# One attention loop: weighted sums six chunks behind the scores, 512-key rooms, three query buffers

**Profiler page.** How to read it: one execution, slowest core, us unless ns; L and a number is a source line. 1 busy time by engine, 2 the same in 40 slices (tenths; PEclk the granted TensorE clock), 3 DMA queues, 4 the chain that set the end, 5 groups by cost and what they waited for, 6 DMA issues and landing times.

```text
span 1152.7 us, 18587 instructions
## 1 busy us (share of the span) xinstructions
PE 1108.0 (96%) x5856; PEld 570.0 (49%) x5856; DVE 822.2 (71%) x1004; ACT 710.3 (62%) x1273; POOL 826.4 (72%) x261
## 2 busy tenths in 40 slices
PE   6999799999999999999999999999999999888995
PEld 5984444444444444444445444444444444226884
DVE  6989676868686867676868685868686767327875
ACT  4540466666666666666666666666666666654664
POOL 1342387979797979797978888888888888552443
PEclk9995699999999999999999999999999999989999
DMA  4130101010101010101010101010101010007541
GB/s 144 58 126 1 28 1 29 1 29 1 29 1 29 0 28 0 29 0 28 0 29 0 28 0 29 0 28 0 29 0 28 1 29 1 1 17 216 166 132 55
DMA packets 36461, 38.89 MB, mean 34 GB/s; under 512 B 5040, under 2 KB 22064, under 8 KB 36400
## 3 DMA queue, kind: packets, MB, share of 16 engines
q1 hardware_dynamic: 36400, 38.23, 11.5%
HBM read 12.78 MB, written 4.19 MB: 15 GB/s over the span
## 4 chain that ended last, share of the span: by engine, by line
PE 87%; DVE 4%; issue 4%; POOL 2%; ACT 1%; DMA 1%; SPq 0%; POOLq 0%; DVEq 0%; ACTq 0%
PE s_ps L886 26%; PE o_ps L895 21%; PE mx_ps L830 20%; PE mx_ps L812 9%; PE den_ps L906 8%; DVE max_part L650 3%; PE s_ps L802 1%; POOL chunk_sum L305 1%; PE mx_ps L886 1%; POOL o_t L478 1%; PE o_ps L802 1%; DMA x_in<-x 1%; POOL chunk_sum L300 0%; ACT probs L579 0%; DMA q_op<-neg_t 0%
## 5 line engine op out<-in xcount | busy, mean ns | idle before, releaser
L650 DVE TENSOR_REDUCE max_part<-mx_ps 128x1 f32<-128x1024 f32 x502 | 589.5, 1218 | 214.2 <-PE mx_ps L830 214.0
L585 ACT ACTIVATE probs<-s_ps 128x512 f32<-128x512 f32 x960 | 544.2, 597 | 283.3 <-PE s_ps L886 257.9
L300 POOL TENSOR_TENSOR chunk_sum<-probs 128x2048 f32<-128x2048 f32 x93 | 426.4, 4585 | 184.5 <-ACT probs L585 112.5
L886 PE MATMUL s_ps<-q_op,k_op 98*128 98x512 f32 x980 | 388.9, 438 | 9.3 <-ACT probs L579 5.2
L830 PE MATMUL mx_ps<-k_op,q_op 96*128 96x512 f32 x1004 | 321.0, 415 | 1.4 <-DVE rot_b L692 0.8
L886 PEld LDWEIGHTS s_ps<-q_op,k_op 98*128 98x128 f32 x980 | 174.0, 190 | 295.6 <-ACT probs L585 254.7
L305 POOL TENSOR_TENSOR chunk_sum<-chunk_sum,probs 128x2048 f32<-128x2048 f32 x62 | 284.6, 4591 | 9.0 <-POOL chunk_sum L300 7.1
L895 PE MATMUL o_ps<-probs,v_sb 128*32 128x512 f32 x2048 | 270.6, 606 | 1.4 <-ACT o_sb L551 1.2
L830 PEld LDWEIGHTS mx_ps<-k_op,q_op 96*128 96x128 f32 x1004 | 190.5, 196 | 65.5 <-DVE max_part L650 29.4
L906 PE MATMUL den_ps<-chunk_sum,ones 128*32 128x512 f32 x768 | 102.9, 609 | 2.4 <-POOL chunk_sum L305 2.4
L895 PEld LDWEIGHTS o_ps<-probs,v_sb 128*32 128x32 f32 x2048 | 41.2, 108 | 96.8 <-issue 61.6
(11 more groups left out here) (80 smaller groups left out, 742.3 us busy)
## 6 DMA issues: line engine op xcount, KB each, us to landing
q_op<-q_hi SPq DMA_DIRECT2D x128, 64.0 KB, 2.0
x_in<-x SPq DMA_DIRECT2D x16, 256.0 KB, 2.6
q_op<-q_lo SPq DMA_DIRECT2D x64, 64.0 KB, 2.0
att_t<-q_hi SPq DMA_DIRECT2D x16, 256.0 KB, 3.3
att_t<-q_lo SPq DMA_DIRECT2D x16, 256.0 KB, 3.4
xe_in<-x SPq DMA_DIRECT2D x16, 256.0 KB, 2.8
out<-o_t SPq DMA_DIRECT2D x16, 256.0 KB, 2.4
wqkv<-w_qkv_t SPq DMA_DIRECT2D x4, 288.0 KB, 4.4
```

The costliest lines, as they stand in the source:

```text
L300: first = on.tensor_tensor(at, probs[:, ring[0], :], probs[:, ring[1], :], ALU.add)
L585: nc.scalar.activation(probs[:, i % PRING, h * QB:(h + 1) * QB], s_ps[:, h % 2, :], ACT.Exp, scale=SCALE).then_inc(exp_done, 1)
L650: nc.vector.tensor_reduce(max_part[:, h * UT + u, keys:keys + 1], unit_room(g, k), AX.X, ALU.max).then_inc(mx_reduced, 1)
L886: nc.tensor.matmul(dst, k_op[:, c * P:(c + 1) * P], q_op[:, b, h, :], start=True, stop=True).then_inc(qk_done, 1)
```

**Timings so far.**

| | before |
|---|---|
| median of the runs, us | 1154.16 |
| profiled execution: time, us | 1154.46 |
| profiled execution: span, us | 1152.7 |
| mean granted TensorE clock | 0.97 |
| PE busy | 1108.0 us, 96% |
| PE weight loads (PEld) | 570.0 us, 49% |
| VectorE (DVE) | 822.2 us, 71% |
| ScalarE (ACT) | 710.3 us, 62% |
| GpSimd (POOL) | 826.4 us, 72% |
| chain that ended last, by engine | PE 87%, DVE 4%, issue 4%, POOL 2%, ACT 1%, DMA 1% |

**Reference program.**

```python
def _L0_attn_ref(x, w_attn, w_out):            # x: (1, 2048, 512), HEAD_DIM = 32
    qkv = x @ w_attn.T
    q, k, v = jnp.split(qkv, [N_EMBED, N_EMBED + HEAD_DIM], axis=2)
    ...
    q = q * cos + _rotate(q) * sin
    k = k * cos + _rotate(k) * sin
    scores = jnp.einsum('bhqd,bkd->bhqk', q, k) * HEAD_DIM ** (-0.5)
    attn = jax.nn.softmax(scores, axis=-1)
    out = jnp.einsum('bhqk,bkd->bhqd', attn, v)
    ...
    return out @ w_out.T
...
x = x + _layernorm(_L0_attn_ref(_layernorm(x, axis=-1), L0_attn_w_attn, L0_attn_w_out), axis=-1)
x = x + _layernorm(_L0_ffn_ref(_layernorm(x, axis=-1), L0_ffn_weight, L0_ffn_scale_weight, L0_ffn_bias), axis=-1)
```

**Patch.**

- `STEPS` is one string now, and its order is new: denominators stand next to weighted sums, and some weighted sums next to each other. The weighted sum of a chunk comes six chunks after its scores (`PV_LAG`), not four.
- A unit is 512 keys wide from the second group on (64 units a group, 64 reductions); in the first group it stays 1,024 wide.
- The six PSUM banks that were two score rooms of 512 and two unit rooms of 1,024 are three rooms of 512 for scores and three for units.
- There are three query buffers, and the queries of group g + 2 are loaded during group g. The loop is unrolled over three groups.
- The maxima are turned at the end of the group; before, after its 15th chunk.
- The reciprocal reads `den_ps` itself; the copy to `den_sb` is gone.
- The scaling of `wffn` moves from the opening to GpSimd's end of the loop, its rounding to ScalarE's.

```diff
-PV_LAG = 4
+PV_LAG = 6
 PRING = 8
-MAXUNITS = HG * UT * KB // 2
+QBUFS = 3
+ROOMS = 3
+MAXUNITS = HG * UT * KB
+FIRST_UNITS = MAXUNITS // 2
...
-STEPS = ("wsstss", "uusswsusu", "swsusus", "wssuustsu",
-         "suswss", "uusstssw", "sswss", "uusswss",
-         "uusswsus", "uswsusus", "wsususs", "ustsususw",
-         "sususwus", "sususwsu", "sustssw", "sstssw")
...
+STEPS = ("uuuwtususussu"
+         "suussusuw"
+         "wtususussu"
+         "susuwusus"
+         "ussuussw"
+         "ussususuw"
+         "usssuusw"
+         "wuusutsuss"
+         "uussuussw"
+         "wtususussu"
+         "uwusussusu"
+         "susuwuss"
+         "usuussuswt"
+         "wususususu"
+         "ssuwss"
+         "ususususuwt")
+LATE_TOTALS = 2
+TAKE_STEP = 6
+ROUND_STEP = 10
+INV_UNITS = (22, 25, 26, 29)
...
-        s_ps = psum("s_ps", [P, 2, QB])
-        mx_ps = psum("mx_ps", [P, 2, 2 * QB])
+        work_ps = psum("work_ps", [P, 2 * ROOMS, QB])
...
+        def unit_room(k):
+
+            return work_ps[:, ROOMS + (k + 1) % ROOMS, :]
+
+        def score_room(b, i):
+
+            return work_ps[:, (HG * KC * b + i) % ROOMS, :]
...
+                    if k >= ROOMS:
+                        pe.wait_ge(mx_reduced, units_before(g) + k - ROOMS + 1)
+                    elif k == 2:
+                        pe.wait_ge(neg_lo_taken, g)
+                    mm = nc.tensor.matmul(unit_room(k), q_tile, k_op[0:QROWS, keys * QB:(keys + 1) * QB],
                                           start=True, stop=True)
...
                 if i == 0:
-                    wait(pe, den_taken, g)
+                    wait(pe, den_inv, INV_PARTS * g)
...
+                        if what == "s":
+                            if score == 0:
+                                pe.wait_ge(m_filled, 32 * (g + 1))
+                            scores(g, b, score)
+                            score += 1
...
+                    if more:
+                        turn_max(g + 1)
...
-                nc.vector.reciprocal(rden[:, cols], den_sb[:, cols]).then_inc(den_inv, 1)
+                nc.vector.reciprocal(rden[:, cols], den_ps[:, cols]).then_inc(den_inv, 1)
...
-                act.wait_ge(den_done, (g + 1) * SUMS)
-                nc.scalar.activation(den_sb[:], den_ps[:], ACT.Copy).then_inc(den_taken, 1)
...
+            act.wait_ge(scaled, KE)
+            split_hi(wffn_hi[:], wffn[:], wffn_split)
             take(NG - 1)
```

More of the change, by code:

```diff
@@ L12 @@
+import itertools
 from contextlib import ExitStack
@@ L53 @@
 assert SUM_ENDS[-1] == KC - 1 and SUMS % 2 == 0
-STEPS = ("wsstss", "uusswsusu", "swsusus", "wssuustsu",
-         "suswss", "uusstssw", "sswss", "uusswss",
-         "uusswsus", "uswsusus", "wsususs", "ustsususw",
-         "sususwus", "sususwsu", "sustssw", "sstssw")
[L61 to L70, removed]
+STEPS = ("uuuwtususussu"
[18 more added lines that the diff above has]
+INV_UNITS = (22, 25, 26, 29)
+INV_PARTS = len(INV_UNITS)
+FINISH_SUM = 2
+SPLIT_STEP = 8
+assert STEPS.count("s") == HG * KC and STEPS.count("u") == MAXUNITS
+assert STEPS.count("w") == KC and STEPS.count("t") == SUMS
 EARLY_UNITS = 2
@@ L92, in build @@
         wout_lo = sb("wout_lo", [P, KE, E], F32R)
-        wffn = sb("wffn", [P, KE, E])
+        scale_b = sb("scale_b", [P, E])
         ident = sb("ident", [P, P])
@@ L191, in build @@
         lo_taken = sem("lo_taken")
-        q_filled = [[sem(f"q_filled{b}_{h}") for h in range(HG)] for b in range(2)]
+        q_filled = [[sem(f"q_filled{b}_{h}") for h in range(HG)] for b in range(QBUFS)]
         mx_done = sem("mx_done")
@@ L250, in span @@
                 body(i)
-        PAIRS = NG // 2
+        TURNS = (NG + QBUFS - 1) // QBUFS
         SLOT_CHUNKS = NQB + 1
@@ L265, in sum_of, with is_group, wide_room, last_room @@
             return next(i for i, end in enumerate(SUM_ENDS) if c <= end)
+        def is_group(g, n):
+            return isinstance(g, int) and g == n
         def unit_at(g, k):
[L270 to L283, removed]
+            if is_group(g, 0):
+                half = FIRST_UNITS // 2
+                return k % half // UT, k % UT, k // half
+            return k // (UT * KB), k // KB % UT, k % KB
+        def wide_room(r):
+            first = (2, 4, 0)[r % ROOMS]
+            return work_ps[:, first:first + 2, :].rearrange("p b n -> p (b n)")
+        def unit_room(k):
+            return work_ps[:, ROOMS + (k + 1) % ROOMS, :]
+        def score_room(b, i):
+            return work_ps[:, (HG * KC * b + i) % ROOMS, :]
+        def last_room(r):
+            first = 2 * (r % ROOMS)
+            return work_ps[:, first:first + 2, :].rearrange("p b n -> p (b n)")
+        def units_before(g):
+            return 0 if is_group(g, 0) else FIRST_UNITS + MAXUNITS * (g - 1)
         def wait_sums(eng, g, i):
@@ L291, in wait_sums, with add_chunks @@
                 wait(eng, chunks_summed, g * SUMS + i + 1)
-        def add_chunks(eng, on, g, b, i, two, whole, triples):
+        def add_chunks(eng, on, g, i, two, whole, triples):
             start, end = SUM_STARTS[i], SUM_ENDS[i]
             at = chunk_sum[:, i % 2, :]
-            ring = [(b * KC + c) % PRING for c in range(start, end + 1)]
+            ring = [c % PRING for c in range(start, end + 1)]
             eng.wait_ge(exp_done, HG * (g * KC + start + 2))
@@ L363, in _ @@
             fill(0, 0)
+            fill(1, 1)
             fill_max(0, 0)
             def turn(j):
-                for b in range(2):
-                    g = 2 * j + b
-                    if isinstance(g, int) and g == 0:
+                for b in range(QBUFS):
+                    g = QBUFS * j + b
+                    if is_group(g, NG):
+                        break
+                    wait(sp, qk_done, HG * KC * g)
+                    if is_group(g, 2):
                         sp.wait_ge(hi_taken, 2 * TILES)
                         sp.wait_ge(lo_taken, 2 * TILES)
[L372 to L378, removed]
+                    if not (isinstance(g, int) and g + 2 >= NG):
+                        fill(g + 2, (b + 2) % QBUFS)
+                    if not is_group(g, NG - 1):
+                        fill_max(g + 1, (b + 1) % QBUFS)
+            span(sp, 1, 2, TURNS, turn)
+            sp.dma_start(wffn[:], w_ffn_t.rearrange("(k p) n -> p k n", p=P)).then_inc(e_loaded, 16)
             sp.wait_ge(pv_done, NG * KC - TAIL)
@@ L442, in finish_lo, with scale @@
                                         ALU.subtract).then_inc(att_ready, 1)
+            def scale():
+                pool.wait_ge(e_loaded, 48)
+                for k in range(KE):
+                    nc.gpsimd.tensor_tensor(wffn[:, k, :], wffn[:, k, :], scale_b[:], ALU.mult).then_inc(scaled, 1)
             def turn(j):
-                for b in range(2):
-                    g = 2 * j + b
-                    mine = range(0, SUMS, 2 if isinstance(g, int) and g == NG - 1 else 1)
-                    triples = 0
-                    before = not (isinstance(g, int) and g == 0)
-                    for n, i in enumerate(mine):
-                        add_chunks(pool, nc.gpsimd, g, b, i, two_summed, chunks_summed, g * TRIPLES + triples)
+                for b in range(QBUFS):
+                    g = QBUFS * j + b
+                    if is_group(g, NG):
+                        break
+                    last = is_group(g, NG - 1)
+                    triples = 0
+                    for i in range(0, SUMS, 2 if last else 1):
+                        if i == FINISH_SUM and not is_group(g, 0):
+                            finish(g - 1)
+                        if i == FINISH_SUM + (2 if last else 1) and not is_group(g, 0):
+                            finish_lo(g - 1)
+                        add_chunks(pool, nc.gpsimd, g, i, two_summed, chunks_summed, g * TRIPLES + triples)
                         triples += SUM_ENDS[i] - SUM_STARTS[i] == 2
[L453 to L456, removed]
+                    if last:
+                        scale()
             pool.wait_ge(wout_split, 1)
@@ L461, in _ @@
             pool.wait_ge(q_turned, TILES)
-            span(pool, 1, 1, PAIRS, turn)
+            span(pool, 1, 1, TURNS, turn)
             def slots(j):
@@ L563, in turn @@
             def turn(j):
[L564 to L572, removed]
+                for b, c in itertools.product(range(QBUFS), range(KC)):
+                    g = QBUFS * j + b
+                    if is_group(g, NG):
+                        break
+                    last = is_group(g, NG - 1)
+                    before = not is_group(g, 0)
+                    n = g * KC + c
+                    if c == TAKE_STEP and before:
+                        take(g - 1)
+                    if c == ROUND_STEP and before:
+                        round_att(g - 1)
                     wait(act, pv_done, n - PRING + 1)
-                    wait_sums(act, 2 * j + b - (c < PRING), sum_of((c - PRING) % KC))
```

(172 more changed lines are left out.)

51 lines of the change are left out of this document (24 added, 27 removed).

**Effect.** Run time went down by 3.0%.

The changed kernel takes 1120.45 us (median of four runs, 1118.03 to 1121.05); beside it the kernel before took 1154.68 us. The ratio is 0.9702, with a 95% interval of 0.9683 to 0.9721: 34 us less.

A forecast was written before the change was run, and what follows sets the result against it. TensorE was taken to set the attention loop's time: 53.0 us a group without waits plus 1.8 of waits gives about 54.8, 2.0 less, or 30 us over 15 groups; forecast 1123 us, range 1102 to 1143.

The forecast's parts named there:

- The price of a stretch: TensorE's attention loop: each block standing alone among full-array matmuls costs about 0.33 us for going over and back.
- The waits that stay: Steady group in the new order: 1.8 us of waits allowed in all, on top of 53.0 us without waits.
- plain work: TensorE per group: 128 full-array matmuls, 29.8 us, and 22 blocks of weighted sums and denominators, 18.9 us; 48.7 us together.
- The smaller reductions: VectorE: 64 reductions of 512 columns at 0.65 to 0.68 us, 42 to 44 us a group; some units will wait.
- The maxima turned at the group's end: Turn to first score: 3.26 us, with 2.6 us of work behind the turn, so about 0.6 us exposed.
- The group: A group of the attention loop takes about 54.8 us, 2.0 less than before; 30 us over 15 groups.
- the sum: The forecast's addition over the kernel: 2.0 us less a group over 15 groups, 30 us; last group and tail even.
- the last group and the tail: Kernel's end: losing the denominator copy but gaining weight scaling and two more weighted sums after the last score, taken as even.
- The way to slower: VectorE and the turn of the maxima stall TensorE 4.4 us per group, 57.4 us a group, ending at 1163 us.

**Why the prediction came out right, and which terms were wrong.**

The time was forecast as 1123 us and measured as 1120.45. The main cause is the one forecast, and the runs show it. TensorE sets the loop's time, and every stretch of four-head weighted sums or denominators among full-array matmuls costs it time for going over and back: in the chain of waits the first block of a stretch takes 0.99 us and each one joined to it 0.86, and the matmul behind a stretch 0.43 us instead of 0.23. The new order has 13 such stretches a group instead of 21, and a steady group takes 54.52 us instead of 56.80. Setting the blocks apart again in the changed kernel, 22 stretches with everything else kept, took the time from 1120.45 to 1164.47 us. A steady group took 57.21 us in it, so at equal stretches the rest of the change gives a steady group nothing on balance. What part of the rest does is let the joined order pay: see the third score room below. The lag of six, the third unit room, the third query buffer and the narrower units were not taken out one by one; which of them the joined order also needs is not shown.

- **The price of a stretch.** Forecast 0.33 us, measured 0.30: with nine stretches more a steady group took 2.69 us more. The Trainium skill says in "TensorEngine Tiling (Array Packing)", Key Properties, that changing the tiling mode drains TensorE; the runs agree that it costs time, 0.30 us a stretch, though no row shows the drain itself.
- **The waits that stay.** Forecast 1.8 us a group. Measured: 48.7 us of plain work and 13 x 0.30 = 3.9 make 52.6, the steady group takes 54.52, so 1.9. Which waits they are was not separated.
- **The smaller reductions.** Put at 0.65 to 0.68 us each, with some units waiting for their small rooms. They average 0.681 us, and VectorE still waits for TensorE, 161.6 us over the kernel; in a steady group 12 of the 64 units wait for VectorE. This term held.
- **The maxima turned at the group's end.** Forecast 0.6 us exposed, as the first score's wait for the maxima. The one idle stretch behind the turn is 0.37 us, but it is another wait: the third unit stands until VectorE has taken the turned maxima out of its room. The size was about right, the wait was not the one named.
- **The group.** Forecast 54.8 us, so 2.0 less than before; a steady group takes 54.52, so 2.3 less. Over 15 groups the steady gain is 34.2 us (forecast 30), but from the loop's first score to the last group's the kernel became only 26.2 us shorter: the jumps in the next point took 13.9 us back, and the first group gave 4.8 more than a steady one.
- **What the sum left out: the jump back.** The loop's body now holds three groups, and at each of its three jumps back a group is 4.1 to 5.5 us longer than its neighbours, 13.9 us in all. TensorE stands for about 3 us with no releaser; then its granted clock averages 0.55 over 3.8 us. With TensorE's loop alone written out the gap stood on VectorE and the time was the same (1120.53 us); with the loops of all five engines written out the kernel took 1111.96 us. In the kernel before, with two groups to a body, such groups were only 0.2 to 0.5 us longer.
- **What the sum took as one more steady group: the first.** It became 7.1 us shorter, from 58.98 to 51.86 us, 4.8 more than a steady one. TensorE now makes four units while it waits for the first maxima, where it stood idle for 2.9 us before, and the granted clock of the group's start is low for less long: 0.50 over 11.7 us before, 0.51 over 4.7 us after. This is read from the two traces and was not tried.
- **What was called even: the last group and the tail.** They became 7.9 us shorter. From the last group's first score to its last denominators it was 58.55 us before and is 45.22 now; busy time of each engine in the two stretches, before and after (length, then TensorE's busy time; the granted clock stands before the last two numbers):

```profile
980.95:1039.50 58.55, 49.70 (x281) 16.29 (x282) 19.06 (x10) 35.03 (x38) 28.91 (x8) 0.91 0.07 19
```

```profile
954.78:1000.00 45.22, 44.42 (x289) 16.84 (x290) 21.15 (x9) 30.86 (x34) 36.63 (x12) 1.00 0.16 47
```

  The chain of waits of the kernel before (976 to 1043 us) shows TensorE held by GpSimd twice, by a sum of three chunks, and by another sum with the division of the group before (L436) behind it:

```profile
988.11 4.57 POOL chunk_sum L300
992.75 4.55 POOL chunk_sum L305
997.44 1.94 PE den_ps L906 x8
...
1011.91 4.52 POOL chunk_sum L305
1016.43 1.23 POOL o_sb L436
```

  After, the first denominator of a group comes seven scores later in the order, and GpSimd's division in the last group stands ahead of its second sum instead of behind it. Some of the 13.3 us goes back to the moved scaling: in the chain of the changed kernel GpSimd scales the weights from 994.19 to 1001.22 us, and the last division starts at 1005.40, over 5 us after the denominators. That these two moves shorten the last group is read from the two traces; neither was tried by itself. Putting the last division ahead of the scaling and the splits won nothing (1119.89 us), since the splits then stood behind it.

So 34.2 us of steady gain, less 13.9 for the jumps, plus 4.8 for the first group and 7.9 for the end, make 33.0 of the 34.1 us by which the profiled execution became shorter. The sum left out 13.9 us one way and 12.7 the other. That these nearly cancel is luck, and that the forecast came within 2.6 us owes as much to it as to the price of a stretch.

The way to slower that the prediction named was that stalls on VectorE and at the turn of the maxima add 4.4 us a group. They did not come. What the prediction did not see is how near another one was. It took the third score room as given; it is what makes joined blocks pay. With two score rooms and all else as changed, 39 of a group's 64 scores waited for ScalarE, a group took 62.57 us and the kernel 1247.72. Joining blocks in the kernel before, with its two rooms, made it slower too: 1196.44 us.

**What to carry to other kernels.**

Count how often TensorE goes over between full-array matmuls and column tiles, price one going over from two neighbouring lines of the chain, and multiply; here that gave the gain of a steady group to within a fifth. Before joining blocks, look at what the lone ones were covering: a block between two pairs of scores is also time for the engine that empties the rooms, and here joining paid only with another room to take over that part. A larger loop body had a price at its jump here, seen on TensorE and on VectorE, so read the period of each turn, not only a steady one; and read the first and the last group by themselves.

**What the runs showed of the hardware that was not expected.**

- At the jump back of a loop with a body of three groups an engine stood some 3 us with no releaser: 3.08 us on TensorE, and 2.94 us on VectorE where TensorE's loop was written out. With all loops written out no such gap over 1 us was left inside the attention loop, but each group took 0.38 us more.
- The profile counts transfers of instructions, in two DMA queues (packets, MB, share of 16 engines). The kernel before, then the changed one:

```profile
q8 instruction: 20, 0.33, 0.1%
q14 instruction: 41, 0.34, 0.1%
```

```profile
q8 instruction: 56, 0.92, 0.4%
q14 instruction: 56, 0.46, 0.1%
```

  With TensorE's loop alone written out the first falls to 43 and the second stays at 56, so the first carries TensorE's code. Between 340 and 900 us it moves nothing in the kernel before and 36 packets in the changed one; at the jump of 447 to 452 us the two queues move 2 and 3. So TensorE's loop of two groups ran without such transfers, and its loop of three had them all along. That the gap is the wait for the loop's first instructions after a jump fits these counts, but is not shown.
- After the gap of 3.08 us TensorE ran at about the lower of its two clock levels (1.2 and 2.4 GHz) for a while. Busy time of each engine in two stretches of the changed kernel, in the gap and behind it; the granted clock stands before the last two numbers:

```profile
447.40:450.40 3.00, 0.00 (x0) 0.00 (x0) 0.28 (x1) 0.27 (x1) 3.00 (x1) 1.00 0.06 16
450.40:454.20 3.80, 3.79 (x15) 1.19 (x19) 1.59 (x3) 0.00 (x0) 1.34 (x1) 0.55 0.33 81
```

  In the second stretch TensorE was busy throughout, at 0.55 of 2.4 GHz; three units took 1.35 us.
- Taking away one PSUM room for scores cost 127 us, almost four times what the whole change brought.
